# Four turns of a transformer kernel written out in place of a loop on the engines

## The chip, the cores and the metric

The kernel runs on one core of a Trainium2 chip. The core has a matrix engine (TensorE, PE in the profile), a vector engine (VectorE, DVE), an activation engine (ScalarE, ACT), a general engine (GpSimd, POOL) and a queue engine that issues transfers (SyncE, SP). Each has its own stream of instructions, and they meet only through semaphores. The metric is the time of one execution on the device in microseconds (us), as the median of several.

## What is computed

The input is eight sequences of 512 rows and 128 columns. Each passes eight layers, every one added to its input after a layer norm:

```python
x = x + _L0_attn_a_ref(_layernorm(x), ...)   # causal attention, 16 heads of 8
x = x + _L0_ffn_ref(_layernorm(x), ...)      # 8 experts, the best 2 mixed
x = x + _L0_attn_b_ref(_layernorm(x), ...)   # causal attention, 16 heads of 8
x = x + _L0_ffn_ref(_layernorm(x), ...)      # the same experts
x = x + _L1_attn_a_ref(_layernorm(x), ...)   # linear attention, 16 heads of 64
x = x + _L1_ffn_ref(_layernorm(x), ...)      # adapters, 8 experts, the best 2 mixed
x = x + _L1_attn_b_ref(_layernorm(x), ...)   # attention with relative positions
x = x + _L1_ffn_ref(_layernorm(x), ...)      # adapters
```

No sequence uses another, and all share the weights, which stay on the chip from the start.

## The kernel before

The engines work on two sequences at a time, x_a and x_b, so there are four turns. In a turn all eight layers run for both sequences: attention for the two together, the experts, linear attention and relative attention for one after the other, the adapters interleaved. Work is written by hand as one list of instructions for each engine (`pe_attn`, `act_attn`, `pool_attn`, `attn` and so on), with explicit semaphores. Each engine has a loop of four passes (`Fori`, on L1640 for TensorE, L924 for ScalarE, L645 for GpSimd, L2156 for VectorE): the list of one turn stands once in its program, and a compare-and-branch at the end leads back. SyncE has three passes (L474) and a fourth turn behind them.

Within a turn the semaphores count from zero, so that waits are for constants. They have to be cleared between turns, and that is a barrier. At the end of its list each engine raises `ended` and then waits for `started`. SyncE (`turn`, L461 to L472) waits until the layers are done and `ended` stands at four, clears the semaphores, raises `started`, stores x_b, and when the stores have landed loads the next x_b:

```python
sp.wait_ge(x_done, 2 * CALLS)
sp.wait_ge(ended, 4)
sp.sem_clear(turn_sems)
sp.nop().then_inc(started, 1)
sp.dma_start(out_rows[2 * b + 1], xs[1][:, :, :]).then_inc(x_out, 16)
```

`started` is not cleared; it counts the turns, and since the pass `b` is a register in the loop, the wait for `b + 2` compares with a register. The same holds for the wait of VectorE for the loaded x (L1673), and for the addresses of SyncE's transfers.

The next x_a is loaded already before the barrier, while x_b goes through its last adapter; its first layer norm and the transposed rows xnT_a (L951, L686) belong to the end of the turn. So what comes first in a turn is TensorE's projection of xnT_a to queries and keys (L1055), then ScalarE's copies of them (L728 and L730), then row products (L1076) and the row maxima on VectorE (L1764). The exponentials of ScalarE (L744) follow. GpSimd begins a turn with a memset (L646). At the end of its list TensorE runs matmuls whose result nobody uses (`fill`, L946), while it waits for the others.

ScalarE needs a table for its function; an instruction that loads one is put into the program where the one in place does not serve. At the head of a loop none is taken to be in place.

Of the kernel before, what the change touches and what calls it, by code (L numbers as in the profile page):

```python
# [113 lines left out]
def build(nc, a_x, a_wq, a_wk, a_wv, a_wo, b_wattn, b_wout, m_ws, m_bs, m_wg, m_wu, m_wd,  # L114
          l_wk, l_wv, l_wq, l_wbeta, l_wout, r_wq, r_wk, r_wv, r_wp, r_bp, r_rel,
          d_gate, d_dw, d_db, d_uw, d_ub, out):
    B = a_x.shape[0]
# [6 lines left out]
    with ExitStack() as ctx:  # L124
# [163 lines left out]
        set_up = sem("vector_set_up")  # L288
        weights = sem("weights_ready")
        started = sem("turn_started")  # L290
        x_in = [sem(f"x_{n}_loaded") for n in "ab"]
        x_out = sem("x_stored")

# [151 lines left out]
        @block.sync  # L445
        def _(sp):
            with nc.allow_non_contiguous_dma(reason="biases by partition"):
                for dst, src in loads:
                    sp.dma_start(dst, src).then_inc(loaded, 16)
            for m in range(2):  # L450
                sp.dma_start(xs[m][:, :, :], x_rows[m]).then_inc(x_in[m], 16)
            for dst, src in expert_loads:
                sp.dma_start(dst, src).then_inc(experts_in, 16)
            for dst, src in lin_loads:
                sp.dma_start(dst, src).then_inc(lin_in, 16)
# [5 lines that stand above are left out]
            def turn(b, last):  # L461
                sp.wait_ge(x_done, 2 * CALLS - 2)
                sp.dma_start(xs[0][:, :, :], x_rows[0 if last else 2 * b + 2]).then_inc(x_in[0], 16)
                sp.dma_start(out_rows[2 * b], a_out).then_inc(x_out, 16)
# [5 lines that stand above are left out]
                sp.wait_ge(x_out, 32 * b + 32)  # L470
                if not last:
                    sp.dma_start(xs[1][:, :, :], x_rows[2 * b + 3]).then_inc(x_in[1], 16)  # L472

            with sp.Fori(0, B // 2 - 1) as b:  # L474
                turn(b, False)
            turn(B // 2 - 1, True)


        def attn_call(n):
# [111 lines left out]
        @block.gpsimd  # L591
        def _(eng):
            zeros = [ident, identb, mask_kq, spread_q, spread_k, mask_row, k_one, val_row] + spaced_q + padded_k
            for z in zeros:
                eng.memset(z[...], 0.0).then_inc(zeroed, 1)
            for o in (keep_ge, head_of, pair_of, before):
                eng.memset(o if o is ones_row else o[...], 1.0).then_inc(zeroed, 1)
            eng.memset(half[:, :], -0.5).then_inc(zeroed, 1)
            eng.wait_ge(zeroed, len(zeros) + 5)
            eng.memset(ones_row, 1.0).then_inc(zeroed, 1)  # L600
            eng.wait_ge(zeroed, len(zeros) + 6)
            eng.memset(values[:, :, :, HD:HD + 1], 1.0).then_inc(zeroed, 1)
            eng.wait_ge(zeroed, len(zeros) + 7)
            for m in (ident, identb):
                eng.affine_select(out=m[:, :], in_=m[:, :], compare_op=ALU.not_equal, fill=1.0, base=0,
                                  pattern=[[-1, P]], channel_multiplier=1).then_inc(const, 1)
            eng.affine_select(out=mask_kq[:, :], in_=mask_kq[:, :], compare_op=ALU.is_ge, fill=MASKED, base=0,
                              pattern=[[1, P]], channel_multiplier=-1).then_inc(const, 1)
            eng.affine_select(out=keep_ge[:, :], in_=keep_ge[:, :], compare_op=ALU.is_ge, fill=0.0, base=0,
                              pattern=[[-1, P]], channel_multiplier=1).then_inc(const, 1)  # L610
            eng.affine_select(out=before[:, :, :], in_=before[:, :, :], compare_op=ALU.is_gt, fill=0.0, base=0,
                              pattern=[[1, E], [-1, E]], channel_multiplier=0).then_inc(const, 1)
            n_const = 5

            for spread, of_slot in ((spread_q, Q_PART), (spread_k, K_PART)):
                for slot, x_part in enumerate(of_slot):
                    v = spread[:, x_part, :, :, slot, :]
                    eng.affine_select(out=v, in_=v, compare_op=ALU.not_equal, fill=1.0, base=0,
                                      pattern=[[-16, H // 2], [-8, 2], [-1, HD]],
                                      channel_multiplier=1).then_inc(const, 1)  # L620
                    n_const += 1
            v = mask_row[:, T - P:T]
            eng.affine_select(out=v, in_=v, compare_op=ALU.is_ge, fill=MASKED, base=0,
                              pattern=[[-1, P]], channel_multiplier=1).then_inc(const, 1)
            n_const += 1
            for hh in range(G4):
                eng.wait_ge(const, n_const)
                eng.affine_select(out=k_one[:, :], in_=k_one[:, :], compare_op=ALU.not_equal, fill=1.0,
                                  base=-(32 * hh + HD), pattern=[[0, 1]],
                                  channel_multiplier=1).then_inc(const, 1)  # L630
                n_const += 1

            for tab, n, width in ((head_of, H, HD), (pair_of, 2, DM)):
                eng.affine_select(out=tab[:, :], in_=tab[:, :], compare_op=ALU.is_ge, fill=0.0, base=0,
                                  pattern=[[-width, n]], channel_multiplier=1).then_inc(const, 1)
                n_const += 1
                eng.wait_ge(const, n_const)
                eng.affine_select(out=tab[:, :], in_=tab[:, :], compare_op=ALU.is_gt, fill=0.0, base=width,
                                  pattern=[[width, n]], channel_multiplier=-1).then_inc(const, 1)
                n_const += 1  # L640
            assert n_const == CONSTS
            pool_norm(eng, 0)
            eng.nop().then_inc(ended, 1)
            eng.wait_ge(started, 1)
            with eng.Fori(0, B // 2) as b:  # L645
                eng.memset(max_tile[:, :, :, :], 0.0).then_inc(s_zero, 1)  # L646
                pool_attn(eng, 0)
                for n in range(2):
                    pool_norm(eng, moe_call(n) + 1)
                pool_attn(eng, 1)  # L650
                for n in range(2, 4):
                    pool_norm(eng, moe_call(n) + 1)
                for n in range(2):
                    pool_norm(eng, lin_call(n) + 1)
                    pool_lin(eng, n)
                for n in range(2):
                    pool_norm(eng, adapter_call(n) + 1)
                for n in range(2):
                    pool_rel(eng, n)
                    pool_norm(eng, rel_call(n) + 1)  # L660
                for n in range(2, 4):
                    pool_norm(eng, adapter_call(n) + 1)
                eng.nop().then_inc(ended, 1)
                eng.wait_ge(started, b + 2)

        def spread_job(w, at):

# [250 lines left out]
        def _(eng):  # L918
# [2 lines left out]
            eng.wait_ge(xnT_ok, 1)  # L921
            eng.nop().then_inc(ended, 1)
            eng.wait_ge(started, 1)
            with eng.Fori(0, B // 2) as b:  # L924
                act_attn(eng, 0, float(HD) ** -0.5)
                for n in range(2):
                    act_moe(eng, n)
# [9 lines left out]
                eng.wait_ge(xnT_ok, CALLS)  # L937
                eng.nop().then_inc(ended, 1)
                eng.wait_ge(started, b + 2)


        def fill(eng, bk, count):
# [685 lines left out]
        def _(eng):  # L1628
# [8 lines left out]
            pe_norm(eng, 0, 6)  # L1637
            eng.nop().then_inc(ended, 1)
            eng.wait_ge(started, 1)
            with eng.Fori(0, B // 2) as b:  # L1640
                pe_attn(eng, 0, w_a)
                for n in range(2):
                    pe_moe(eng, n)
                pe_attn(eng, 1, w_b)
                for n in range(2, 4):
                    pe_moe(eng, n)
                for n in range(2):
                    pe_lin(eng, n)
                pe_adapters(eng, 0)
                for n in range(2):  # L1650
                    pe_rel(eng, n, w_r)
                pe_adapters(eng, 2)
                eng.nop().then_inc(ended, 1)
                fill(eng, 3, 6)
                eng.wait_ge(started, b + 2)


        @block.vector
        def _(eng):
# [493 lines left out]
            norm_rows(0)  # L2153
            eng.nop().then_inc(ended, 1)
            eng.wait_ge(started, 1)
            with eng.Fori(0, B // 2) as b:  # L2156
                steps[0] = 0
                attn(0, 16 * b + 16)
                for n in range(2):
# [9 lines left out]
                adapters(2, 16 * b + 32)  # L2169
                eng.nop().then_inc(ended, 1)  # L2170
                eng.wait_ge(started, b + 2)


# [25 lines left out]
```

## Time and profile before

| what | value |
|---|---|
| timed runs, three | 3769.31, 3770.71, 3771.27 us (median 3770.71) |
| profiled execution | 3765.51 us |
| its span, first to last instruction | 3763.6 us |
| mean granted clock of TensorE | 0.991 |
| TensorE busy | 3535.8 us, 94% |
| VectorE, ScalarE, GpSimd busy | 61%, 46%, 22% |

The span holds a start of some 41 us, in which weights are loaded and rearranged, and four turns of some 930 us. A start of a turn is found where TensorE first runs L1055: at 41.06, 971.29, 1904.80 and 2834.52 us. "Seam" here means the stretch from the last work of a turn to there. "Issue" in the profile is time in which an engine waited for nothing that the profile shows. [...]

### The profile page before, as it was taken

The numbers are of one execution on the slowest core, as the hardware profiler recorded it, in microseconds if no ns is written. First come the engines' busy times: TensorE is split into PE (matmuls) and PEld (weight loads), VectorE is DVE, ScalarE is ACT, GpSimd is POOL, SyncE is SP. The second block draws the span as 40 slices with busy tenths as digits, with TensorE's granted clock in tenths as the row PEclk, the third lists the DMA queues.
The fourth block names the chain that finished last, engine by engine and source line by source line (L and its number), as shares of the span: only waits on it lengthen the run. The fifth ranks groups of instructions, "written<-read, shape, count | busy, mean of one in ns | idle before, by whom it ended". The sixth has DMA issues, their size and how long they took to land.

```text
span 3763.6 us, 78185 instructions
## 1 busy us (share of the span) xinstructions
PE 3535.8 (94%) x30803; PEld 2396.7 (64%) x30879; DVE 2281.3 (61%) x7482; ACT 1730.3 (46%) x3542; POOL 823.1 (22%) x1374
## 2 busy tenths in 40 slices
PE   6999999988999999998899999999889999999988
PEld 3666667766566666776556566776655656677666
DVE  4546455677554645667755555557676555456776
ACT  3425333476442523356644252335664335234656
POOL 3202023411120302332021030233302102033330
PEclk9999999999999999999999999999999999999999
DMA  3000000000000000000000000000000000000000
GB/s 90 2 1 2 1 1 1 2 2 2 13 1 1 2 1 1 1 2 2 1 13 1 1 2 1 1 1 2 2 1 13 1 1 1 1 1 1 2 2 9
DMA packets 27032, 17.47 MB, mean 5 GB/s; under 512 B 9425, under 2 KB 26274, under 8 KB 26658
## 3 DMA queue, kind: packets, MB, share of 16 engines
q1 hardware_dynamic: 26658, 12.32, 1.2%
q8 instruction: 254, 4.16, 0.5%
q14 instruction: 120, 0.98, 0.1%
HBM read 10.22 MB, written 2.10 MB: 3 GB/s over the span
## 4 chain that ended last, share of the span: by engine, by line
PE 72%; DVE 10%; POOL 7%; ACT 6%; issue 4%; SPq 1%; DVEq 0%; another core or an unknown queue 0%; POOLq 0%
PE banks L1264 9%; PE banks L1231 8%; PE banks L1226 8%; PE banks L1076 5%; PE banks L1115 5%; POOL work L564 5%; PE banks L1130 4%; PE banks L1055 3%; PE banks L1318 3%; PE banks L1570 3%; ACT work L894 2%; ACT work L888 2%; PE banks L1385 2%; PE banks L1583 2%; DVE work L2075 2%
## 5 line engine op out<-in xcount | busy, mean ns | idle before, releaser
L1764 DVE CUSTOM_DVE_ANT_0 work<-banks,mask_row 128x512 f32<-128x512 f32 (+3 forms) x1024 | 433.9, 487 | 277.4 <-PE banks L1076 277.4
L721 ACT ACTIVATE work<-banks 128x512 f32<-128x512 f32 x352 | 209.3, 597 | 654.1 <-PE banks L1226 638.9
L1855 DVE TENSOR_TENSOR work<-work,banks 128x512 f32<-128x512 f32 x352 | 242.0, 688 | 426.4 <-PE banks L1231 404.6
L521 POOL TENSOR_TENSOR rstd<-rstd,half 128x4 f32<-128x4 f32 x65 | 65.6, 1009 | 1915.9 <-DVE rstd L1686 1915.9
L744 ACT ACTIVATE work<-banks 128x384 f32<-128x384 f32 (+1 forms) x768 | 358.8, 534 | 250.5 <-PE banks L1115 250.0
L1115 PE MATMUL banks<-work 32*128 32x512 f32 (+3 forms) x2048 | 443.7, 464 | 6.5 <-DVE work L1764 3.9
L1264 PEld LDWEIGHTS banks<-wd,work 128*128 128x128 f32 (+2 forms) x4096 | 355.0, 189 | 135.3 <-issue 131.4
L1076 PE MATMUL banks<-work 32*128 32x384 f32 (+3 forms) x2048 | 406.1, 457 | 11.9 <-ACT work L730 6.4
L1264 PE MATMUL banks<-wd,work 128*128 128x128 f32 (+2 forms) x4096 | 365.8, 278 | 0.0
L532 POOL TENSOR_SCALAR_AFFINE_SELECT work<-work 128x128 f32<-128x128 f32 (+1 forms) x768 | 253.4, 333 | 457.8 <-ACT work L744 434.5
L1076 PEld LDWEIGHTS banks<-work 32*128 32x128 f32 x2048 | 218.1, 184 | 116.2 <-issue 78.2
L1115 PEld LDWEIGHTS banks<-work 32*128 32x128 f32 x2048 | 243.0, 183 | 76.7 <-ACT work L744 39.4
L888 ACT ACTIVATE work<-work 128x512 f32<-128x512 f32 (+3 forms) x512 | 244.6, 553 | 86.4 <-DVE work L2091 86.4
L2075 DVE TENSOR_TENSOR work<-work,banks 128x512 f32<-128x512 f32 (+1 forms) x384 | 211.8, 593 | 73.4 <-PE banks L1544 51.0
L1570 PE MATMUL banks<-ident,work 128*128 128x128 f32 x1280 | 198.4, 287 | 44.9 <-ACT work L894 44.9
L2085 DVE CUSTOM_DVE_ANT_0 work<-banks,mask_row 128x512 f32<-128x512 f32 (+3 forms) x512 | 224.2, 486 | 21.8 <-PE banks L1555 21.8
L894 ACT ACTIVATE work<-banks 128x512 f32<-128x512 f32 (+1 forms) x384 | 187.8, 524 | 84.1 <-PE banks L1570 79.4
L1521 PEld LDWEIGHTS banks<-work,relT 128*128 128x128 bf16 x6144 | 187.4, 98 | 24.4 <-DVE work L2061 12.1
L1570 PEld LDWEIGHTS banks<-ident,work 128*128 128x128 f32 x1280 | 139.8, 143 | 94.7 <-ACT work L894 75.2
L1521 PE MATMUL banks<-work,relT 128*128 128x64 bf16 x6144 | 190.8, 193 | 7.8 <-POOL work L541 5.4
L564 POOL TENSOR_SCALAR_AFFINE_SELECT work<-work 128x256 f32<-128x256 f32 x256 | 179.8, 741 | 24.7 <-DVE work L2061 24.7
L1231 PE MATMUL banks<-xnT_a,wu 128*128 128x512 f32 x352 | 181.4, 597 | 2.0 <-DVE work L1855 2.0
(321 smaller groups left out, 6541.4 us busy)
## 6 DMA issues: line engine op xcount, KB each, us to landing
x_a<-in_L_attn_a_x_dram SPq DMA_DIRECT2D x5, 256.0 KB, 3.0
x_b<-in_L_attn_a_x_dram SPq DMA_DIRECT2D x4, 256.0 KB, 3.4
wg<-in_L_ffn_Wg_dram SPq DMA_DIRECT2D x2, 512.0 KB
wu<-in_L_ffn_Wu_dram SPq DMA_DIRECT2D x2, 512.0 KB
wd<-in_L_ffn_Wd_dram SPq DMA_DIRECT2D x16, 64.0 KB
out_dram<-work SPq DMA_DIRECT2D x4, 256.0 KB, 3.1
out_dram<-x_b SPq DMA_DIRECT2D x4, 256.0 KB, 3.7
wk_l<-in_L_attn_a_Wk_dram SPq DMA_DIRECT2D x1, 512.0 KB, 3.6
```

The source lines that it names most:

```text
L564: eng.affine_select(out=v, in_=v, compare_op=ALU.is_gt, fill=0.0, base=IC * c, pattern=[[0, H], [1, IC]], channel_multiplier=-1).then_inc( ...
L744: eng.activation(prob4[:, g % 2, hh, C_AT[j]:C_AT[j] + C_N[j]], bank(column_bank(c))[:, 0:C_N[j]], ACT.Exp).then_inc(s_exp, 1)
L888: eng.activation(v, v, ACT.Exp, bias=r_neg_max[:, h % RING, t:t + 1]).then_inc(r_p, 1)
L1076: m = eng.matmul(bank(row_bank(("row", k)))[:, col:col + N], q4[own, g % NG, P * t:P * t + P], k4[own, g % NG, 0:N], start=True, stop=True)
L1115: m = eng.matmul(bank(column_bank(c))[:, col:col + N], k4[own, g % NG, P * s:P * s + P], q4[own, g % NG, P * s:T], start=True, stop=True)
L1226: eng.matmul(bank(i % 2), wg[:, i, :], xnTs[n % 2][:, :], start=True, stop=True).then_inc(m_g, 1)
L1231: eng.matmul(bank(2 + i % 2), wu[:, i, :], xnTs[n % 2][:, :], start=True, stop=True).then_inc(m_u, 1)
L1264: m = eng.matmul(bank(expert_bank(e))[:, P * t:P * t + P], hidden[row:row + rows, i % HSLOTS, P * t:P * t + P], wd[row:row + rows, i, :], ...
L1521: m = eng.matmul(bank(k % 4)[:, 64 * (q % 8):64 * (q % 8) + 64], relT[:, rp, first:first + P], q_masked[c % 2][:, qp, q % IC, :], start=(g ...
L1570: m = eng.transpose(bank(5 + k % 2)[:, P * (b - first):P * (b - first) + P], r_prob[:, h % RING, ROW_AT[t] + P * s:ROW_AT[t] + P * s + P], ...
L1764: m = eng.tensor_tensor_reduce(out=summed[:, k % 2, col:col + N], in0=bank(bk)[:, col:col + N], in1=mask_row[:, T - N:T], scale=1.0, scala ...
L2075: eng.tensor_tensor(v, v, bank(r)[:, 0:JOB_N[j]], ALU.add).then_inc(r_sum, 1)
```

## The change

The loops of the engines are replaced by loops of the program that writes them, so the four turns stand one behind the other in each engine's list. `b` is then a number: the waits for `started` and for the loaded x compare with constants, and the transfers of SyncE have constant addresses. Behind its wait for `started` each of the four engines raises a new semaphore, `entered`, for which nobody waits. TensorE's filler matmuls at the end of a turn are four in place of six.

```diff
+        entered = sem("turn_entered")
@@ SyncE
-            with sp.Fori(0, B // 2 - 1) as b:
-                turn(b, False)
-            turn(B // 2 - 1, True)
+            for b in range(B // 2):
+                turn(b, b == B // 2 - 1)
@@ GpSimd, and in the same way ScalarE, TensorE and VectorE
-            with eng.Fori(0, B // 2) as b:
+            for b in range(B // 2):
...
                 eng.nop().then_inc(ended, 1)
                 eng.wait_ge(started, b + 2)
+                eng.nop().then_inc(entered, 1)
@@ TensorE
                 eng.nop().then_inc(ended, 1)
-                fill(eng, 3, 6)
+                fill(eng, 3, 4)
                 eng.wait_ge(started, b + 2)
+                eng.nop().then_inc(entered, 1)
```

On TensorE the end of a turn stood like this before: the last products of the adapter, the transposes of xn_a, the fillers, then register arithmetic and the branch.

```order
L1469 MATMUL banks<-work 128x128 x15
L951 MATMUL banks<-ident,xn_a 128x128 [waits norm_rows] x4
L946 MATMUL banks<-relT,identb 128x512 x6
L1655 REGISTER_ALU
L1640 REGISTER_ALU [waits turn_started]
L1640 COMPARE_AND_BRANCH
```

After the change the end of turn 1 and the head of turn 2 stand in one row (lines are two further down).

```order
L1471 MATMUL banks<-work 128x128 x15
L953 MATMUL banks<-ident,xn_a 128x128 [waits norm_rows] x4
L948 MATMUL banks<-relT,identb 128x512 x4
L1057 MATMUL banks<-xnT_a,spaced_q_a 32x512 [waits turn_started]
L1057 MATMUL banks<-xnT_a,spaced_q_a 32x512 x3
L1057 MATMUL banks<-xnT_a,padded_k_a 32x512 x4
```

The wait for the signal has moved from an instruction ahead of the branch to the first matmul of the next turn, and the branch is gone.

On ScalarE the loop before began with a table load, then came four pairs of copies of queries and keys, and the first exponentials (L744).

```order
L924 UNCONDITIONAL_BRANCH [waits norm_columns,turn_started]
L728 ACT_TABLE_LOAD
L728 ACTIVATE work<-banks 128x512 [waits attn_padded_products]
L730 ACTIVATE work<-banks,k_one 128x512 [waits attn_padded_products]
...
L728 ACTIVATE work<-banks 128x512 [waits attn_padded_products]
L730 ACTIVATE work<-banks,k_one 128x512 [waits attn_padded_products]
L744 ACTIVATE work<-banks 128x512 [waits attn_scores_columns] x4
```

After the change the head of turn 2 reads as follows (lines are one further down).

```order
L687 ACTIVATE xnT_a<-banks 128x512 [waits norm_transposed]
L729 ACTIVATE work<-banks 128x512 [waits norm_columns,turn_started,attn_padded_products]
L731 ACTIVATE work<-banks,k_one 128x512 [waits attn_padded_products]
...
L729 ACTIVATE work<-banks 128x512 [waits attn_padded_products]
L731 ACTIVATE work<-banks,k_one 128x512 [waits attn_padded_products]
L745 ACT_TABLE_LOAD
L745 ACTIVATE work<-banks 128x512 [waits attn_scores_columns] x4
```

The table load has moved from ahead of the first copy to ahead of the first exponential, behind the copies; in turn 1 it is gone.

## Rows read from the trace of the kernel before

**Rows 1.** The page, head and part 1: busy time, share, instructions of each engine
```profile
span 3763.6 us, 78185 instructions
PE 3535.8 (94%) x30803; PEld 2396.7 (64%) x30879; DVE 2281.3 (61%) x7482; ACT 1730.3 (46%) x3542; POOL 823.1 (22%) x1374
```

**Rows 2.** Chain of waits, first seam: start us, us, what
```profile
966.21 1.24 PE banks L946 x5
967.45 3.84 issue
```

**Rows 3.** Timeline, first seam: start us, us, engine line op, idle before
```profile
967.34 0.38 SPq L469 DMA_DIRECT2D out_dram<-x_b  x1
967.61 0.95 POOL L646 MEMSET work<- 128x1024 f32 x1 [2.99 <-SPq L467]
969.90 1.28 ACT L728 ACT_TABLE_LOAD   x1 [3.12 <-issue]
```

**Rows 4.** Timeline, start of turn 1: TensorE, ScalarE, GpSimd
```profile
41.06 1.93 PE L1055 MATMUL banks<-xnT_a,spaced_q_a 128*32 128x512 f32 x8 [8.82 <-SPq L458]
...
40.99 1.28 ACT L728 ACT_TABLE_LOAD   x1 [6.78 <-SPq L458]
...
41.03 0.95 POOL L646 MEMSET work<- 128x1024 f32 x1 [10.47 <-SPq L458]
```

**Rows 5.** Waits of TensorE: who waited for whom: us in total, times, longest
```profile
PE banks L1055 <- issue: 11.3, 3, 3.9
...
PE banks L1385 <- issue: 8.3, 8, 1.0
```

**Rows 6.** Transfer queues in 967.3 to 971.3: packets, MB, share of 16 engines
```profile
q14 instruction: 4, 0.03, 3.7%
q8 instruction: 1, 0.02, 2.3%
```

**Rows 7.** The page, part 3: the same queues over the whole run
```profile
q8 instruction: 254, 4.16, 0.5%
q14 instruction: 120, 0.98, 0.1%
```

**Rows 8.** Timeline, second seam: GpSimd, TensorE
```profile
1900.99 0.95 POOL L646 MEMSET work<- 128x1024 f32 x1 [3.69 <-SPq L467]
...
1904.80 1.94 PE L1055 MATMUL banks<-xnT_a,spaced_q_a 128*32 128x512 f32 x8 [3.92 <-issue]
...
1914.83 0.93 PE L1076 MATMUL banks<-work 32*128 32x384 f32 x8
```

**Rows 9.** Timeline, third seam: GpSimd, TensorE
```profile
2831.09 0.95 POOL L646 MEMSET work<- 128x1024 f32 x1 [2.94 <-SPq L467]
...
2834.52 1.07 PE L1055 MATMUL banks<-xnT_a,spaced_q_a 128*32 128x512 f32 x8 [3.54 <-issue]
...
2843.07 0.93 PE L1076 MATMUL banks<-work 32*128 32x384 f32 x8
```

**Rows 10.** Timeline behind the first seam: TensorE's group of eight row products
```profile
982.68 0.93 PE L1076 MATMUL banks<-work 32*128 32x384 f32 x8
```

**Rows 11.** Windows: busy us of each engine, granted clock, DMA share, GB/s
```profile
971.30:975.30 4.00, 3.22 (x19) 0.96 (x22) 0.00 (x0) 1.29 (x2) 0.00 (x0) 0.66 0.25 70
...
2834.50:2838.50 4.00, 3.18 (x26) 0.95 (x30) 0.00 (x0) 1.67 (x3) 0.00 (x0) 1.00 0.26 72
```

**Rows 12.** Timeline of ScalarE in turn 1: the first exponentials
```profile
60.78 1.57 ACT L744 ACTIVATE work<-banks 128x512 f32<-128x512 f32 x3 [6.12 <-PE banks L1115]
```

**Rows 13.** Timeline of ScalarE: the same two table loads in turns 1 and 2
```profile
533.83 1.28 ACT L801 ACT_TABLE_LOAD   x1
679.52 1.28 ACT L846 ACT_TABLE_LOAD   x1
...
1465.37 1.28 ACT L801 ACT_TABLE_LOAD   x1
1612.52 1.28 ACT L846 ACT_TABLE_LOAD   x1
```

More of the change, by code:

```diff
@@ L923, in _ @@
             eng.wait_ge(started, 1)
-            with eng.Fori(0, B // 2) as b:
+            for b in range(B // 2):
                 act_attn(eng, 0, float(HD) ** -0.5)
@@ L1639, in _ @@
             eng.wait_ge(started, 1)
-            with eng.Fori(0, B // 2) as b:
+            for b in range(B // 2):
                 pe_attn(eng, 0, w_a)
@@ L1653, in _ @@
                 eng.nop().then_inc(ended, 1)
-                fill(eng, 3, 6)
+                fill(eng, 3, 4)
                 eng.wait_ge(started, b + 2)
+                eng.nop().then_inc(entered, 1)
         @block.vector
@@ L2155, in _ @@
             eng.wait_ge(started, 1)
-            with eng.Fori(0, B // 2) as b:
+            for b in range(B // 2):
                 steps[0] = 0
@@ L2171, in _ @@
                 eng.wait_ge(started, b + 2)
+                eng.nop().then_inc(entered, 1)
 _INS = ['L0_attn_a_x', 'L0_attn_a_Wq', 'L0_attn_a_Wk', 'L0_attn_a_Wv', 'L0_attn_a_Wo', 'L0_attn_b_W_attn',
```

## The prediction

> **What bounds the kernel now.** I read the page first: TensorE is busy for 94% of the span [rows 1], so inside a turn there is little that an edit of control flow could shorten. Then the seams between the turns, in the chain of waits: after the last filler matmul at 967.45 the chain holds 3.84 us of "issue", time in which TensorE waited for nothing that the profile shows, and only then, at 971.29, comes the first product of turn 2 [rows 2]. The list of waits says that this happens three times, 11.3 us in all, the largest idle of TensorE under that name; the next one is 8.3 us over eight places of at most 1.0 us [rows 5].
>
> What the 3.84 us are is read from the other engines at the same seam [rows 3]. All of them wait for one signal, `started`, which SyncE gives just before it issues the store of x_b at 967.34. GpSimd's first instruction of the new turn runs at 967.61, 0.27 us later. ScalarE's first runs at 969.90 and TensorE's at 971.29. So the barrier was open for GpSimd at 967.61 at the latest, and the other two came 2.3 and 3.7 us behind it, though nothing in the program holds them. At the start of turn 1 the same signal is awaited, but the branch behind it leads forward to the next instruction: there ScalarE starts at 40.99, GpSimd at 41.03, TensorE at 41.06 [rows 4]. The difference is the backward branch. What it costs follows the size of the loop: GpSimd has 1374 / 4 = 344 instructions a turn, ScalarE 886, TensorE 15,400 with its weight loads [rows 1]. And within 4 us of the signal five packets of code are moved, four on one instruction queue and one on the other [rows 6]. Over the run 374 such packets carry 5.14 MB [rows 7], 66 bytes for each of the 78,185 instructions [rows 1]: nearly all code is fetched as it runs, in every turn anew. [...]
>
> [...]
>
> **The change part by part.** *Loops written out.* No engine branches back, so TensorE should follow the signal as it does in turn 1, 0.03 us behind GpSimd [rows 4]. What goes at the three seams: 971.29 - 967.61 = 3.68 [rows 2, 3], 1904.80 - 1900.99 = 3.81 [rows 8], 2834.52 - 2831.09 = 3.43 [rows 9]; 10.92 us less 3 x 0.03, so 10.8 us. TensorE's first products are what the next steps wait for, so all of this is on the path. The wait for the signal itself stays, and with it the barrier: turn 2 still starts only when all four engines have ended turn 1 and the semaphores are cleared. The code grows fourfold, but what is fetched does not, since all of it but GpSimd's loop is fetched in each turn already.
>
> *Constants and the new signal.* The register arithmetic before the branch goes; one instruction that raises `entered` comes in behind the wait on four engines, and nobody waits for it. The trace shows neither by itself. Both lie within what GpSimd needs from SyncE's issue to its memset, 0.27 us with wait, arithmetic and branch [rows 3]. I take 0 and allow 0.27 us a seam either way, 0.8 us in all. SyncE's transfers with constant addresses go with this.
>
> *Fillers six to four.* Five that the trace holds take 1.24 us [rows 2], 0.25 us each, so TensorE is through at about 966.95 in place of 967.45. It would otherwise reach the wait just as the signal comes; now it idles about 0.6 us. Cost nothing, unless the clock falls.
>
> *Table load.* Written out, ScalarE's load of 1.28 us in front of the turn's first copy goes; in turns 2 to 4 one stands in front of the first exponential instead. ScalarE is idle for 6.12 us ahead of that one [rows 12] and the load waits for nothing, so it is hidden; without this cover it would cost 1.28 us a turn, 3.8 us. The load that goes gains nothing further: at the first seam it ended at 971.18 [rows 3], before TensorE's first product stood, and with the load out of the way ScalarE waits for that product all the same.
>
> *What is late next: the clock.* From the first product to the group of eight row products takes 2843.07 - 2834.52 = 8.55 us in turn 4 [rows 9], but 1914.83 - 1904.80 = 10.03 in turn 3 [rows 8] and 982.68 - 971.29 = 11.39 in turn 2 [rows 2, 10]. [...] It fell after idle times of 3.84 and 3.92 us [rows 2, 8], and did not after 3.54 [rows 9]. With about 0.6 us of idle I expect it to stay up at all three seams: 2.84 + 1.48 = 4.3 us more. The bounds are 0, if it falls all the same, and 3 x 2.84 = 8.5, if the timed runs lose in every seam what the profile loses in the worst.
>
> *What moves without an edit.* One stretch in the linear attention (from one table load of ScalarE to another) took 145.69 us in turn 1 and 147.15 in turn 2 [rows 13]; turn 3 went as turn 1, turn 4 as turn 2. The code is the same, so it depends on when the turn starts. Three starts move. If turns 2 and 4 turn short it gives 2.9 us, if turn 3 turns long it costs 1.5; I take 0.
>
> *Sum.* 10.8 + 4.3 = 15.1 us. The profiled execution took 3765.5 us (span 3763.6 and 1.9 around it), which becomes 3750.4. The median of the timed runs, 3770.7, is 5.2 us above it; I see nothing in the change that would touch that distance, so the median becomes **3755.6 us**, 0.4% less.
>
> **The rivals.** *The clock falls anyway.* TensorE also has gaps shortly ahead of the seam and one behind the first products, and the linear attention shows that the same work can fall either way. For it: two seams of three. Against it: the third seam stayed at full clock with 3.54 us of idle. Gain 10.8: 3759.9 us.
>
> *The timed runs lose in all three seams.* They are longer than the profile, and a lower clock is the only thing in the trace that varies between like turns. Gain 10.8 + 8.5: 3751.4 us.
>
> *It does not do what it says: the idle is not the branch.* If a branch is cheap and the hand-over itself is slow on TensorE, writing out the turns saves at most GpSimd's 0.27 us at three seams: 3769.9 us, no change. Against it stand turn 1, where TensorE is 0.03 us behind GpSimd after the same signal [rows 4], and the packets of code in the gap [rows 6]. [...]
>
> *Slower: the fetch is late elsewhere.* [...] If it came late inside the turns, each time would cost what it cost at a seam, about 3.6 us. Four such stalls eat the 15.1 us, seven make the kernel slower by more than 0.2%; three in each of turns 2 to 4 give 32 us, 3788 us. Against it: the loop's body runs through the same volume of code in every turn now, and outside the seams no idle named "issue" on TensorE is over 1.0 us [rows 5].
>
> **How the numbers follow.** Forecast 0.55, clock falls anyway 0.24, loss in all seams 0.08, idle not the branch 0.08, fetch late elsewhere 0.05. About 0.2%, 7.5 us, is what a measurement of this kernel can tell from no change, so faster means under 3763.2. The first three are faster; I take 0.02 off for a turn that goes long on top: faster 0.85, same 0.10, slower 0.05. The range takes in the first three with their bounds: down to 3770.7 - 10.8 - 8.5 - 2.9 = 3748.5, up to 3770.7 - (10.8 - 0.8) + 1.5 = 3762.2, rounded to 3762.5.
>
> **What would show it.** Right: at each seam TensorE's first product within 0.1 us of GpSimd's memset, no "issue" idle of some 3.5 us, no burst of code packets behind the signal, ScalarE's table load ahead of the first exponential with idle time left, and 8.6 us from the first product to the group of eight. Wrong: TensorE still trailing GpSimd by microseconds, or 10 us and more to that group, or new idle named "issue" inside the turns.

## The result: 20 to 24 us less, twice what the idle at the seams was

| | before | changed |
|---|---|---|
| timed runs, median (range) | 3770.01 us (3764.59 to 3771.27) | 3746.38 us (3739.93 to 3749.60) |
| ratio, with 95% interval | | 0.9938 [0.9921, 0.9955] |
| profiled execution, span | 3765.51, 3763.6 us | 3749.60, 3747.9 us |
| mean granted clock in it | 0.991 | 0.990 |

The changed kernel is faster, as forecast, but by 23.6 us where 15.1 were forecast, and its time lies 2.1 us below the low end of the range. Two further measurements of it gave 3747.68 us (ratio 0.9948 [0.9934, 0.9961]) and 3745.50 us (0.9949 [0.9933, 0.9964]). A ratio here is not that of the two medians; a gain read from it can differ from theirs by up to 3 us.

The page of the changed kernel, head, part 1 and the queues of part 3, answers [rows 1, 7]:

```profile
span 3747.9 us, 78144 instructions
...
PE 3535.9 (94%) x30871; PEld 2392.5 (64%) x30871; DVE 2280.6 (61%) x7482; ACT 1728.5 (46%) x3541; POOL 822.7 (22%) x1374
...
q8 instruction: 247, 4.05, 0.5%
...
q14 instruction: 117, 0.96, 0.1%
```

The code that is fetched has not grown: 364 packets against 374. TensorE's busy time is the same in total. In the three stretches from a turn's first product to the group of eight row products it fell from 27.58 to 23.25 us, and elsewhere this execution was busy 4.4 us more than the one before; the span is shorter by idle time. TensorE's waits, answering [rows 5] (us in total, times, longest us):

```profile
PE banks L1387 <- issue: 8.3, 8, 1.0
...
PE banks L980 <- issue: 3.4, 7, 0.7
...
PE banks L1057 <- SPq L468: 0.7, 3, 0.3
```

The 11.3 us of "issue" in front of the turn's first product are gone; instead three waits of at most 0.3 us for SyncE's signal stand there. No new idle named "issue" has come up inside the turns: the other two entries stood in the kernel before as well, the first in [rows 5], the second as

```profile
PE banks L978 <- issue: 3.7, 8, 0.7
```

The timeline of the first seam, answering [rows 3] (start us, us, engine, line, operation, idle before it):

```profile
969.09 0.39 SPq L470 DMA_DIRECT2D out_dram<-x_b  x1
...
969.16 1.07 PE L1057 MATMUL banks<-xnT_a,spaced_q_a 128*32 128x512 f32 x8 [0.27 <-SPq L468]
...
969.17 0.95 POOL L646 MEMSET work<- 128x1024 f32 x1 [2.68 <-SPq L468]
...
970.28 0.60 ACT L729 ACTIVATE work<-banks 128x512 f32<-128x512 f32 x1 [1.62 <-PE banks L1057]
```

TensorE starts 0.07 us behind SyncE's store, where it was 3.95, and 0.01 us ahead of GpSimd. ScalarE's first work is a copy that waits for TensorE's product; the table load has gone to the first exponential, with idle time left behind it (ScalarE, turn 2):

```profile
981.26 1.28 ACT L745 ACT_TABLE_LOAD   x1
...
987.37 1.09 ACT L745 ACTIVATE work<-banks 128x512 f32<-128x512 f32 x2 [4.83 <-PE banks L1117]
```

In the 4 us behind the first signal one packet of code moves, where five moved [rows 6]; in the same stretch behind the other two signals none does. At the first seam (queue, packets, MB, share of the 16 engines):

```profile
q1 hardware_dynamic: 642, 0.32, 25.9%
q14 instruction: 1, 0.01, 0.5%
```

And the clock stays up. The groups of eight row products (TensorE's timeline, L1078, answering [rows 8 to 10]) come 8.55 us behind the first product at the first seam (977.71 - 969.16), and so they do at the other two, as at full clock in [rows 9]; the window behind the first seam (columns as in [rows 11]) has a granted clock of 1.00, which is full speed:

```profile
977.71 0.93 PE L1078 MATMUL banks<-work 32*128 32x384 f32 x8
...
1893.94 1.07 PE L1057 MATMUL banks<-xnT_a,spaced_q_a 128*32 128x512 f32 x8 [0.25 <-SPq L468]
...
1902.49 0.93 PE L1078 MATMUL banks<-work 32*128 32x384 f32 x8
```

```profile
969.20:973.20 4.00, 3.20 (x26) 0.89 (x30) 0.04 (x1) 1.28 (x2) 0.92 (x1) 1.00 0.28 88
```

So for the profiled pair the sum came out: from SyncE's stores to the three groups it was 41.6 us before and is 25.9 now, 15.8 us less, and the executions differ by 15.9. The forecast had 15.1. What it did not have is the distance between these two executions and the timed ones.

### The profile page after: what moved, and what is told of

Read it like the earlier page. It is cut to its first block, busy times and chain, and to the rows that moved or that the text cites. A ratio compares the mean times of both kernels' runs of the same rounds, so it can differ in the third digit from the quotient of the medians.

```text
span 3747.9 us, 78144 instructions
## 1 busy us (share of the span) xinstructions
PE 3535.9 (94%) x30871; PEld 2392.5 (64%) x30871; DVE 2280.6 (61%) x7482; ACT 1728.5 (46%) x3541; POOL 822.7 (22%) x1374
## 3 DMA queue, kind: packets, MB, share of 16 engines
q1 hardware_dynamic: 26658, 12.32, 1.2%
q8 instruction: 247, 4.05, 0.5%
HBM read 10.22 MB, written 2.10 MB: 3 GB/s over the span
## 4 chain that ended last, share of the span: by engine, by line
PE 72%; DVE 10%; POOL 7%; ACT 6%; issue 4%; SPq 1%; DVEq 0%; another core or an unknown queue 0%; POOLq 0%
PE banks L1266 9%; PE banks L1233 8%; PE banks L1228 8%; PE banks L1078 5%; PE banks L1117 5%; POOL work L564 5%; PE banks L1132 4%; PE banks L1057 3%; PE banks L1320 3%; PE banks L1572 3%; ACT work L895 2%; ACT work L889 2%; PE banks L1387 2%; PE banks L1585 2%; DVE work L2078 2%
## 5 line engine op out<-in xcount | busy, mean ns | idle before, releaser
L1078 PE MATMUL banks<-work 32*128 32x384 f32 (+3 forms) x2048 | 407.6, 459 | 11.2 <-ACT work L731 6.4
L1078 PEld LDWEIGHTS banks<-work 32*128 32x128 f32 x2048 | 218.8, 185 | 114.8 <-issue 78.0
L1523 PEld LDWEIGHTS banks<-work,relT 128*128 128x128 bf16 x6144 | 187.4, 98 | 23.6 <-DVE work L2064 11.2
```

The source lines that it names most:

```text
L1078: m = eng.matmul(bank(row_bank(("row", k)))[:, col:col + N], q4[own, g % NG, P * t:P * t + P], k4[own, g % NG, 0:N], start=True, stop=True)
L1523: m = eng.matmul(bank(k % 4)[:, 64 * (q % 8):64 * (q % 8) + 64], relT[:, rp, first:first + P], q_masked[c % 2][:, qp, q % IC, :], start=(g ...
```

## The experiments

My theory was that behind the backward branch each engine with a long loop stands still while its code is fetched, and that the idle time so made costs clock as well. The rivals were that the hand-over itself is slow, that the new signal, the constants or the fillers carry the gain, and that the clock has nothing to do with the idle time. Two numbers are given for each trace below: the **lag**, from SyncE's store of x_b to TensorE's first product, and the **head**, from that product to the end of its wait for the group of eight row products (the start of 32x384 x8). At full clock the head is 8.55, as behind the third seam of before, with 1.00 in its window [rows 9, 11]. Lag and head together are the time from store to group.

| trace | lag at seams 1, 2, 3 | head at seams 1, 2, 3 |
|---|---|---|
| before, as profiled | 3.95, 4.05, 3.67 | 11.39, 10.03, 8.55 |
| before, second trace (e7) | 3.98, 4.53, 4.29 | 10.04, 11.39, 12.54 |
| before, third trace (e8) | 3.87, 4.27, 3.66 | 10.09, 9.89, 10.09 |
| changed | 0.07, 0.08, 0.08 | 8.55, 8.55, 8.55 |
| loops kept, with a hint (e2) | 0.66, 0.53, 0.61 | 8.55, 8.54, 8.55 |
| two turns in a loop (e3) | 0.07, 4.00, 0.09 | 8.55, 9.87, 8.54 |
| TensorE alone written out (e4) | 0.04, 0.05, 0.06 | 10.86, 12.60, 12.51 |
| TensorE alone in a loop (e9) | 4.58, 4.13, 4.35 | 12.05, 12.28, 10.22 |
| idle put back (e5) | 3.68, 3.69, 3.70 | 12.43, 12.37, 12.32 |
| the same, filled (e6) | 3.83, 3.85, 3.85 | 8.55, 8.55, 8.55 |

### The changed kernel again

No edit, to see whether the excess over the forecast is there a second time.

> The changed kernel once more, beside the kernel before, for the size and for the granted clock of each run. If the gain is what the two profiles show (3765.5 to 3749.6 us, 15.9 us), the medians on one chip lie 15 to 17 us apart, ratio 0.9955 to 0.996. If the kernel before loses more clock in its usual runs than in its profile, they lie 20 to 25 us apart, ratio about 0.994, and the runs' times follow their granted clock: some 1.5 us for each 0.001 of mean clock.

3747.68 us (3743.73 to 3750.13) against 3768.00: 20.3 us, ratio 0.9948 [0.9934, 0.9961]. Lags and heads are those of the first trace within 0.01 us. The excess over 15.1 us is real, though smaller than the first comparison had it.

### Loops kept, with a hint

The kernel before, with one option (`hint_back_edge`) on the four engines' loops. With it the trace holds 16 instructions more, 78,201 in place of 78,185 [rows 1]: at the head of each of the four passes one BRANCH_PREFETCH_HINT on GpSimd, ScalarE, TensorE and VectorE. The trace gives them so (line, engine's queue, operation, times run, ns of the shortest, the median and the longest, us of the first and the last):

```profile
L645 POOLq BRANCH_PREFETCH_HINT  x4: 31/31/47, 41.2 to 2817.3; - x4
...
L924 ACTq BRANCH_PREFETCH_HINT  x4: 31/31/45, 41.2 to 2817.5; - x4
...
L1640 PEldq BRANCH_PREFETCH_HINT  x4: 31/33/50, 41.2 to 2817.6; - x4
...
L2156 DVEq BRANCH_PREFETCH_HINT  x4: 39/42/56, 41.2 to 2817.6; - x4
```

SyncE's loop, the register waits, the six fillers and the table load at the loop's head stay.

```diff
-            with eng.Fori(0, B // 2) as b:
+            with nc.Fori(0, B // 2, engines=bass.OrderedEngineSet([eng.engine]), hint_back_edge=True) as b:
```

> [...] Theory (the seam's idle is the fetch of code behind the branch): TensorE's first product comes within 0.5 us of GpSimd's memset at all seams, in place of 3.4 to 3.8, and the time falls by 10.8 us and by the clock that the seams lost, 15 to 22 us in all: 3748 to 3755. Rival (the branch or the register wait itself is slow on TensorE, or the barrier is): the idle stays and the time is within 3 us of before, about 3770.

3745.91 us (3744.25 to 3749.97), ratio 0.9947 [0.9933, 0.9960]: the whole gain, with the loops in place. The timeline of its first seam:

```profile
969.84 0.38 SPq L469 DMA_DIRECT2D out_dram<-x_b  x1
...
970.15 0.95 POOL L646 MEMSET work<- 128x1024 f32 x1 [3.02 <-SPq L467]
970.28 1.28 ACT L728 ACT_TABLE_LOAD   x1 [0.99 <-SPq L467]
970.50 1.06 PE L1055 MATMUL banks<-xnT_a,spaced_q_a 128*32 128x512 f32 x8 [0.54 <-issue]
...
979.05 0.93 PE L1076 MATMUL banks<-work 32*128 32x384 f32 x8
```

TensorE follows the store by 0.66 us, ScalarE by 0.44; both had been microseconds late [rows 3]. The branch, its register arithmetic and the comparison with a register are all still executed, and together they are worth no more than the 0.6 us of lag that are left, which the time doesn't show. The compare-and-branch at the end of TensorE's loop is in both traces, in before and then with the hint (columns as above):

```profile
L1640 PEldq COMPARE_BRANCH  x4: 83/3702/3987, 967.3 to 3761.0; - x4
```

```profile
L1640 PEldq COMPARE_BRANCH  x4: 88/418/500, 969.8 to 3741.7; - x4
```

The shortest is the last in each, which leads out of the loop. What costs is therefore not the hand-over, nor a branch as such, but the branch back without the hint. Constants, the new signal, the fillers and the place of the table load carry nothing that these runs can tell.

That the cost is a fetch is the likely reading, and packets bear on it, though not as the prediction had it. Packets of code behind the signal are not by themselves a stall: with the hint three move in the 4 us behind it, none in the 4 us ahead of it.

```profile
q8 instruction: 1, 0.02, 1.7%
q14 instruction: 2, 0.02, 1.6%
```

Over the run the hint saves nine packets, three on q8 and six on q14, 365 against 374, as if each of the three engines with a long loop (TensorE, VectorE, ScalarE) fetched one less at each of the three seams. Which packet holds the target, no trace names.

### Two turns in a loop of two passes

```diff
-            with eng.Fori(0, B // 2) as b:
+            with eng.Fori(0, B // 4) as two:
+              for own in range(2):
+                b = two * 2 + own
```

> Two turns written out inside a loop of two passes: one branch back in place of three, at the second seam; waits for the signal against a register stay, the new signal and four fillers are as in the changed kernel. Theory: first and third seam as in the changed kernel (TensorE at GpSimd's memset), the second keeps 3.4 to 3.9 us of idle and may lose clock; time 4 to 8 us above the changed kernel, 3750 to 3755. Rival (it is the constants, the register waits or the fillers): all three seams alike, the time that of the changed kernel or that of before.

3751.60 us (3749.34 to 3757.50), ratio 0.9964 [0.9950, 0.9977]: 3.9 us above e1 by the medians, with intervals that overlap, so it is the trace that decides. Seams 1 and 3, where the code runs straight on, are closed; seam 2, where the branch is left, is not. The timeline there:

```profile
1892.11 0.38 SPq L470 DMA_DIRECT2D out_dram<-x_b  x1
...
1896.08 0.95 POOL L648 MEMSET work<- 128x1024 f32 x1 [6.54 <-issue]
1896.11 1.93 PE L1061 MATMUL banks<-xnT_a,spaced_q_a 128*32 128x512 f32 x8 [4.17 <-issue]
...
1896.16 1.28 ACT L731 ACT_TABLE_LOAD   x1 [4.44 <-issue]
```

The stall follows the branch from seam to seam. And GpSimd, which before was 0.27 us behind the store in its loop of 344 instructions [rows 1, 3], comes 3.97 us behind it now that its loop holds 688. The lag does not follow the size of the loop, though: TensorE, with twice the instructions, is 4.00 us behind the store, within the 3.66 to 4.53 of before, ScalarE is 4.05 behind it where it was 2.40 to 3.06, and so three engines with very different loops start within 0.08 us of each other. Why ScalarE is later is not shown. What the runs show is that GpSimd's loop of 344 instructions goes free (0.27 us) and its loop of 688 stalls (3.97), and that TensorE's, of 15,400 and of 30,800, stalls at every branch back without the hint (3.66 to 4.58). What happens between 344 and 688, no run here shows.

### TensorE alone written out, and TensorE alone in a loop

In e4 the kernel before has only TensorE's loop replaced; in e9 the changed kernel has only TensorE's loop back.

```diff
@@ e4, against before, TensorE only
-            with eng.Fori(0, B // 2) as b:
+            for b in range(B // 2):
@@ e9, against changed, TensorE only
-            for b in range(B // 2):
+            with eng.Fori(0, B // 2) as b:
```

> TensorE's turns alone written out, the other engines keep their loops. Theory (each engine fetches for itself, and whoever is last sets the seam): TensorE's first 16 products follow GpSimd's memset at once, but ScalarE still comes 2.3 us behind the signal, loads its table for 1.28 us and copies only then, at about 971.2 in place of 972.4 of the first seam: a gain of about 1.2 us a seam, 3.6 us, and TensorE idles some 2.5 us behind its first products, so the clock may fall all the same: 3762 to 3767. Rival (TensorE's branch is the whole of it): 3746 to 3755.

> The changed kernel with TensorE's loop kept: the other engines are written out, TensorE branches back three times. Theory (the last engine to have its code sets the seam, and that is TensorE): 3.6 to 4.5 us from SyncE's store of x_b to TensorE's first product at every seam, though ScalarE and GpSimd stand ready, and the clock falls as in the kernel before; the time is within 3 us of before. Rival (the seam is the sum of what each engine loses): a gain of 8 us or more.

e4 took 3758.52 us (3754.94 to 3761.83), ratio 0.9978 [0.9969, 0.9987]. The first seam (timeline):

```profile
971.45 0.38 SPq L469 DMA_DIRECT2D out_dram<-x_b  x1
971.49 1.07 PE L1055 MATMUL banks<-xnT_a,spaced_q_a 128*32 128x512 f32 x8
...
974.00 1.28 ACT L728 ACT_TABLE_LOAD   x1 [3.10 <-issue]
975.29 0.60 ACT L728 ACTIVATE work<-banks 128x512 f32<-128x512 f32 x1
...
976.52 1.14 PE L1076 MATMUL banks<-work 32*128 32x512 f32 x6 [3.10 <-ACT work L730]
```

TensorE starts with the store and then stands for ScalarE, which still comes late behind its own branch, 2.55 us behind the store: 3.10 us where this wait is at most 0.8 in the changed kernel. So ScalarE's stall, hidden behind TensorE's before, is late next. The gain of about 8 us is more than the 3.6 that were expected, and the time lies between the ranges of theory and rival. In the traces, store to group over three seams is 36.1 us, against 41.6, 46.8 and 41.9 in the three traces of before (mean 43.4): 7.3 us less. The wait for ScalarE takes back 7.0 us (3.10, 3.20 and 3.11 in place of three times 0.80) of the 11.9 us, and the clock loses 3.3 us in place of 5.7: nothing at the first seam and some 1.65 at each of the others (the granted clock over the three heads is 1.00, 0.87 and 0.86). Why less is not shown.

e9 took 3761.91 us (3760.00 to 3764.71), ratio 0.9992 [0.9983, 1.0000]: with TensorE's loop alone all of the gain is lost but 3.0 us by the ratio, 5.4 by the medians (within 3 of before was expected). Its first seam, SyncE and GpSimd, then TensorE:

```profile
966.62 0.38 SPq L470 DMA_DIRECT2D out_dram<-x_b  x1
966.70 0.95 POOL L646 MEMSET work<- 128x1024 f32 x1 [2.68 <-SPq L468]
```

```profile
971.20 1.93 PE L1057 MATMUL banks<-xnT_a,spaced_q_a 128*32 128x512 f32 x8 [4.78 <-issue]
```

GpSimd is 0.08 us behind the store, TensorE 4.58. TensorE's loop alone takes nearly all of the gain away, and TensorE alone written out brings less than half of it: TensorE and ScalarE have to come through the seam together.

The time of e9 is not closed by its seams. They are 47.6 us from store to group, 4.2 more than the average of before, and yet it took 3 to 5 us less. The rest of its span is 3713.8 us, where three traces of before have 3722.0 to 3724.5 and three of the changed kernel 3718.1 to 3722.5. So sums over seams account for the time of one execution only to some 5 us, and why this rest is short stays open.

The two runs also tell whose code a queue carries. On q8 there are as many packets over the run as before when TensorE loops (e9, first line), and as many as in the changed kernel when it does not (e4, second line):

```profile
q8 instruction: 254, 4.16, 0.4%
...
q8 instruction: 247, 4.05, 0.4%
```

So TensorE's code comes on q8. At all 13 seams at which it branches back without a hint (three traces of before, e3, e9) one packet of q8 starts 0.9 to 2.0 us behind the store, and TensorE's first product follows the end of that packet by 1.5 to 1.8 us, while the lag itself runs from 3.66 to 4.58. Late packets go with late products. With the hint a packet of q8 starts 1.0 to 1.6 us behind the store as well, but TensorE's product is there before it, at 0.53 to 0.66. This is the nearest that the traces come to showing the fetch.

### The same idle without a branch, and the same filled

To price the clock by itself, both kernels keep the turns written out and hold TensorE back by a wait of about the old length: behind the signal GpSimd runs four memsets in a chain, and TensorE waits for the last. In e6 TensorE runs filler matmuls in that time, in e5 it idles.

```diff
@@ GpSimd, e5 and e6, against changed
+                for k in range(4 if b else 0):
+                    eng.memset(max_tile[:, :, :, :] if k < 3 else max_tile[:, 0, :, :], 0.0).then_inc(paused, 1)
+                    eng.wait_ge(paused, 4 * b - 3 + k)
@@ TensorE, e5
+                if b:
+                    eng.wait_ge(paused, 4 * b)
@@ TensorE, e6
+                if b:
+                    fill(eng, 3, 17)
+                    eng.wait_ge(paused, 4 * b)
```

> The changed kernel, with an idle time put back at the three seams that has no branch in it: behind the signal GpSimd runs four memsets, one after another, some 3.7 us, and TensorE's first product waits for them. TensorE stands idle as long as in the kernel before, ScalarE behind it. Theory (idle of this length at this place lets the clock fall): 3 x 3.7 = 11.1 us of delay over the changed kernel and clock on top, so that the time comes near that of the kernel before, and 4 to 9 us above the next run. From the first product to the group of eight row products 10 to 11.4 us at two or three of the seams. Rival (the clock loss came with the branch or by chance): 11 us over the changed kernel, no more, and 8.55 us to that group.

> As the run with the idle put back, but TensorE runs 17 filler matmuls, some 3.6 us, while it waits for the memsets. The delay is the same; only the idle is not. Theory: the clock stays up, 8.55 us from the first product to the group of eight at all three seams, and the time is 11 us above the changed kernel, 4 to 9 us under the run without the fillers. Rival (the clock does not depend on this idle): the two runs are alike within 2 us.

e5: 3765.52 us (3760.34 to 3769.75), ratio 0.9996 [0.9987, 1.0005], the time of before without any branch. e6: 3757.85 us (3752.43 to 3759.76), ratio 0.9970 [0.9959, 0.9981]. TensorE's first seam in e5, then in e6:

```profile
970.56 1.94 PE L1061 MATMUL banks<-xnT_a,spaced_q_a 128*32 128x512 f32 x8 [3.88 <-POOL work L648]
...
982.99 0.93 PE L1082 MATMUL banks<-work 32*128 32x384 f32 x8
```

```profile
967.22 3.83 PE L952 MATMUL banks<-relT,identb 128*128 128x512 bf16 x17 [0.27 <-SPq L469]
...
970.98 1.06 PE L1061 MATMUL banks<-xnT_a,spaced_q_a 128*32 128x512 f32 x8
...
979.53 0.91 PE L1082 MATMUL banks<-work 32*128 32x384 f32 x6
```

And the windows of 4 us behind the first product, in e5 and in e6 (columns as in [rows 11]):

```profile
970.60:974.60 4.00, 3.60 (x16) 0.56 (x16) 0.00 (x0) 0.93 (x2) 0.91 (x1) 0.50 0.21 62
```

```profile
971.00:975.00 4.00, 3.19 (x27) 0.86 (x30) 0.01 (x1) 1.28 (x2) 0.79 (x1) 1.00 0.19 58
```

The work comes as late in both (970.56 and 970.98). After 3.88 us of idle the granted clock is 0.50, and the head takes 12.43 us; after 3.83 us of fillers it is 1.00 and 8.55. This difference costs 7.7 us by the medians, 9.8 by the ratios. That this idle time in front of the head brings the clock down is shown. What it costs goes from about half of the idle (5.7 of 11.9 us on average in the kernel before) to most of it (e5, 7.7 to 9.8 of 11.1 us). The heads of e5 lose 11.5 us, more than the times differ by; the rest of its span is short, like that of e9, with 3715.1 us.

### Two more traces of before

No edit; 3772.05 us and 3768.34 us, spans 3770.0 and 3766.4.

> The kernel before once more, for a second trace of it. If its usual runs lose more clock at the seams than the one profile that was shown, the three times from the first product to the group of eight sum to more than 8.55 + 10.03 + 11.39 = 30.0 us here, up to 34.2 us if all three fall as the worst did. If they lose it inside the turns instead, this sum is 26 to 30 us.

> A third trace of the kernel before, for the same question: the sum of the three times behind the seams over 30.0 us, or not, beside the time of this run.

The windows behind the three first products in e7:

```profile
975.90:979.90 4.00, 3.41 (x16) 0.67 (x16) 0.00 (x0) 1.44 (x3) 0.00 (x0) 0.62 0.25 70
...
1906.70:1910.70 4.00, 3.21 (x19) 0.83 (x22) 0.00 (x0) 1.28 (x2) 0.00 (x0) 0.59 0.24 70
...
2836.90:2840.90 4.00, 3.62 (x16) 0.62 (x16) 0.00 (x0) 0.92 (x2) 0.00 (x0) 0.50 0.25 70
```

All three seams lose clock here, and in e8 all three too (0.61, 0.65 and 0.61). In the nine seams of the three traces, one stayed at full clock: the third of the profile that the prediction read [rows 9]. The loss over three heads, against 3 x 8.55, is 4.3 us in that profile, 8.3 in e7 and 4.4 in e8, 5.7 on average. With e3, e5 and e9, 15 of the 16 seams that open with an idle of 3.5 us or more lost clock.

### Fillers, a warm start, and the changed kernel a third time

```diff
@@ e10, against changed
-                fill(eng, 3, 4)
+                fill(eng, 3, 6)
@@ e11, against changed: TensorE, before its first wait for `started`
+            fill(eng, 3, 26)
```

> The changed kernel with six fillers at the end of a turn, as before. Theory: six end about when the signal comes, so TensorE's first product moves by at most 0.2 us a seam, and the clock stays up either way (8.55 us to the group of eight): within 2 us of the changed kernel. Rival (the two fillers less matter): 3 us or more apart.

> The changed kernel with 26 filler matmuls ahead of turn 1, where TensorE waits 8.8 us for the loads. The traces show 10.1 to 12.4 us from turn 1's first product to the group of eight, against 8.55 at full clock. If the clock is the cause here as at the seams, this becomes 8.55 and the time falls by 1.5 to 3.8 us against the changed kernel in the same call. If not, no change.

> The changed kernel on this chip, to compare with the three others of this call: 18 to 24 us under the kernel before.

3743.44 us (ratio 0.9942 [0.9927, 0.9956]), 3743.72 us (0.9940 [0.9926, 0.9954]) and 3745.50 us (0.9949 [0.9933, 0.9964]). Six fillers do no harm: lag 0.16 to 0.22, head 8.55. The warm start works where it was put. TensorE at the start of turn 1 in e11, then in e12:

```profile
31.95 8.03 PE L948 MATMUL banks<-relT,identb 128*128 128x512 bf16 x26
40.84 1.07 PE L1057 MATMUL banks<-xnT_a,spaced_q_a 128*32 128x512 f32 x8 [0.86 <-SPq L459]
...
49.40 0.91 PE L1078 MATMUL banks<-work 32*128 32x384 f32 x7
```

```profile
40.49 1.93 PE L1057 MATMUL banks<-xnT_a,spaced_q_a 128*32 128x512 f32 x8 [8.29 <-SPq L459]
...
50.76 0.93 PE L1078 MATMUL banks<-work 32*128 32x384 f32 x8
```

The head of turn 1 is 8.56 us after the fillers and 10.27 after 8.29 us of idle. A gain of some 2 us is what the medians of e11 and e12 differ by, but their intervals overlap, so it is not shown in the time; nor is a difference between the changed kernel, e2, e10 and e11.

## Why the prediction was wrong, point by point

The direction held, and so did the two parts of the mechanism: idle behind the branch, and clock behind the idle. The time lies below the range because the clock term was too small and because the sum was set against a median that was itself not firm.

*Loops written out, 10.8 us.* Right for the profile it was read from: the three lags there sum to 11.67 us and to 0.23 now, so 11.4 are gone; TensorE does not even keep the 0.27 us that GpSimd had, and which the term left to it. Over the three traces of before the lags average 12.1, so the term is 11.9.

*"What it costs follows the size of the loop."* Not so: in e3 GpSimd with 688 instructions a pass, ScalarE with some 1770 and TensorE with 30,800 start within 0.08 us of each other, 3.97 to 4.05 us behind the store. The forecast did not use the slope, so this did not move the time.

*The idle is not the branch* (chance 0.08). Half of it holds, and not the half that mattered: a branch can be cheap, for with the hint TensorE's takes 0.42 us and the idle goes (e2); but then the idle is not the hand-over, it comes with the branch back without the hint, 3.70 us (both medians of four).

*Constants, signal, fillers: 0.* Right within what can be measured (e2, e10). TensorE was expected to idle some 0.6 us before the signal; it is 0.23 to 0.27.

*Table load: hidden.* Right, 4.83 us of idle are left behind it. But the sentence that its removal gains nothing held only since ScalarE's branch went with TensorE's: e4 shows ScalarE as the one that is late next, which the prediction did not price.

*The clock, 4.3 us.* **This is the first step that failed, by its size.** That it falls through the idle (0.50 in e5) and stays up without it (1.00 in e6 and in the changed kernel) was right. But 2.84 + 1.48 + 0 was read off one execution, in which the third seam happened to stay at full clock (1.00 in its window, 0.66 in the first [rows 11]). I took that seam as evidence that a slightly shorter idle loses nothing; e8 lost 1.5 us at the same seam after about the same lag (3.66 against 3.67). Three traces lose 5.7 us on average and up to 8.3, so 4.3 was 1.4 too small; e5 against e6 gives 7.7 to 9.8, for an idle that costs clock at all three seams. The rival *the timed runs lose in all three seams*, which had 0.08, is right in that two of three traces do. Its 3751.4 us is also nearer to the measured time, but that is in part luck: its 8.5 us of clock is farther from 5.7 than the forecast's 4.3. And *the clock falls anyway*, with 0.24, did not occur at the seams in any of the three traces of the changed kernel.

*"I see nothing in the change that would touch that distance."* **This is the second step, and the larger part of the miss.** The distance was 5.2 us from the profiled execution up to the median of three runs. The changed kernel's median lies 3.2 us below its profiled execution, so that 8.4 us of the miss of 9.2 arose there; the other 0.8 is that between the profiled executions, 15.9 against 15.1. Over 49 further runs the kernel before averages 3766.8 us (3756.8 to 3774.3) and the changed kernel, over 15, 3746.2 (3739.9 to 3752.8). So the median that I subtracted from was 3.9 us high against this average, and both kernels spread by 6 us and more to either side. The spread goes with the clock: within the runs of either kernel, a mean granted clock lower by 0.001 goes with 1.3 us (correlations -0.72 and -0.87), and on average the clock is 0.990 before and 0.992 in the changed kernel, a gain that the two profiles do not show (0.991 and 0.990). A median of three was used as if it were exact, and the range had no width for it.

*The sum again.* Of the 20.7 us between the two averages, the seams give 17.5 by the traces: store to group over three seams 43.4 on average before, 25.9 now. Some 1.6 us are the rest of the turns, which averages 916.9 us in 12 stretches of before and 916.5 in 12 of the changed kernel; single stretches of one kernel differ by up to 6 us, so this may be chance. About 1.5 us stay open, less than these traces can tell. Against the forecast of 3755.6 that is 3.9 us for the median, 2.4 for the seams (1.1 of lag, 1.4 of clock, rounded), 1.6 and 1.5 for the rest: 9.4 us, down to 3746.2.

*Slower: the fetch is late elsewhere* (0.05). Did not occur: outside the seams no idle named "issue" on TensorE is over 1.0 us, as before.

## What to carry to other kernels

A loop of 688 instructions and more cost GpSimd, ScalarE and TensorE here 2.4 to 4.6 us at each branch back, one of 344 cost GpSimd 0.24 to 0.27; before writing such a loop out, give it the hint, which gave the same time here (0.9947 against 0.9948) with each loop's body standing once in place of four times. Price an idle of the matrix engine with the clock that follows it, from several executions and not from one, and look for the engine that stalls right behind the one that is repaired. Before a sum of some 15 us is set against a median, know how far the runs of the same kernel lie apart, and put that into the range.

## What was unexpected of the hardware

- GpSimd, 0.24 to 0.27 us behind the store with 344 instructions a pass, was 3.97 us behind it with 688 (e3), as late as TensorE with 30,800.
- One hint instruction in the loop brought TensorE's lag from 3.7 to 4.5 us down to 0.53 to 0.66, and the time to that of straight code (0.9947 against 0.9948).
- The lag behind the same branch is not constant: 3.66 to 4.53 us in three traces of one kernel, 4.58 once in e9. The end of one packet of code varies with it.
- After an idle of 3.5 to 4.8 us the clock loss of the same stretch was anything from 0 to 4.0 us; only with fillers, or without the idle, was it 0 every time.
